# Bias-and-sum exponentials for the softmaxes of phases two and three, with a new issue order

**Profiler page.** How to read it: one execution, slowest core, us unless ns; L and a number is a source line. 1 busy time by engine, 2 the same in 40 slices (tenths; PEclk the granted TensorE clock), 3 DMA queues, 4 the chain that set the end, 5 groups by cost and what they waited for, 6 DMA issues and landing times.

```text
span 1906.7 us, 42716 instructions
## 1 busy us (share of the span) xinstructions
PE 1780.2 (93%) x16352; PEld 1550.3 (81%) x16352; DVE 1566.4 (82%) x4487; ACT 1300.4 (68%) x2400; POOL 605.9 (32%) x473
## 2 busy tenths in 40 slices
PE   6899999999986489999999999999999999999995
PEld 5777878778775278988888888898888888888885
DVE  4488888888885668888888899888888899999985
ACT  3368887787875456666666666666665678887775
POOL 0022222322322323333333333333333333334432
PEclk9799999999997589999999999999999999999998
DMA  4322231221200323222222223322222223333211
GB/s 147 109 68 65 65 102 49 70 75 49 85 24 26 95 79 106 73 73 62 73 73 73 67 68 92 84 73 72 63 73 72 71 72 95 94 95 95 70 56 56
DMA packets 152459, 143.28 MB, mean 75 GB/s; under 512 B 40512, under 2 KB 144064, under 8 KB 152128
## 3 DMA queue, kind: packets, MB, share of 16 engines
q1 hardware_dynamic: 152256, 140.56, 26.7%
HBM read 98.59 MB, written 33.55 MB: 69 GB/s over the span
## 4 chain that ended last, share of the span: by engine, by line
PE 84%; ACT 6%; DVE 5%; issue 2%; DMA 2%; POOL 1%; SPq 0%; ACTq 0%; POOLq 0%; DVEq 0%
PE bank L300 24%; PE bank L302 23%; PE bank L301 23%; PE bank L991 3%; PE bank L540 2%; PE bank L675 1%; ACT ur L601 1%; ACT xr L601 1%; PE bank L547 1%; PE bank L686 1%; PE bank L1147 1%; DVE big L768 1%; DVE sm L763 1%; PE bank L874 1%; PE bank L1034 1%
## 5 line engine op out<-in xcount | busy, mean ns | idle before, releaser
L1210 ACT ACTIVATE bank<-bank,ffb 128x512 f32<-128x512 f32 x384 | 253.7, 661 | 344.4 <-PE bank L302 343.0
L300 PE MATMUL bank<-f_h,ws_h 128*128 128x256 f32 (+1 forms) x1600 | 469.1, 293 | 3.0 <-DVE f_l L554 1.9
L302 PE MATMUL bank<-f_h,ws_l 128*128 128x256 f32 (+1 forms) x1600 | 456.1, 285 | 0.0
L301 PE MATMUL bank<-f_l,ws_h 128*128 128x256 f32 (+1 forms) x1600 | 455.8, 285 | 0.0
L1293 DVE TENSOR_TENSOR ws_l<-bank,ws_h 128x512 fp32r<-128x512 f32 x384 | 263.2, 686 | 119.0 <-ACT ws_h L1217 118.4
L300 PE MATMUL bank<-xt_h,f_h 128*128 128x512 f32 x768 | 308.7, 402 | 9.1 <-DVE ws_l L1293 9.0
L300 PEld LDWEIGHTS bank<-f_h,ws_h 128*128 128x128 f32 x1600 | 302.0, 189 | 16.6 <-DVE f_l L554 3.9
L301 PEld LDWEIGHTS bank<-f_l,ws_h 128*128 128x128 f32 x1600 | 303.1, 189 | 12.3
L302 PEld LDWEIGHTS bank<-f_h,ws_l 128*128 128x128 f32 x1600 | 302.4, 189 | 3.0
L301 PE MATMUL bank<-xt_l,f_h 128*128 128x512 f32 x768 | 301.3, 392 | 0.0
L302 PE MATMUL bank<-xt_h,f_l 128*128 128x512 f32 x768 | 299.6, 390 | 0.0
(11 more groups left out here) (204 smaller groups left out, 3883.9 us busy)
## 6 DMA issues: line engine op xcount, KB each, us to landing
xr<-xs SPq DMA_DIRECT2D x48, 512.0 KB, 4.2
big<-xs SPq DMA_DIRECT2D x192, 128.0 KB, 4.3
stage<-w SPq DMA_DIRECT2D x18, 512.0 KB, 5.0
xraw<-x_cols SPq DMA_DIRECT2D x16, 512.0 KB, 4.9
adji<-adj_in SPq DMA_DIRECT2D x64, 128.0 KB, 4.7
big<-big SPq DMA_DIRECT2D x32, 256.0 KB, 5.3
xs<-big SPq DMA_DIRECT2D x16, 512.0 KB, 2.9
xs<-u2b SPq DMA_DIRECT2D x16, 512.0 KB, 2.9
```

Of the source, the lines that this page charges most:

```text
L300: pe.matmul(out_ap, lh, rh, start=first and start, stop=False, skip_group_check=True)
L301: pe.matmul(out_ap, lh, rl, start=False, stop=False, skip_group_check=True)
L302: return pe.matmul(out_ap, ll, rh, start=False, stop=last, skip_group_check=True)
L1210: act.activation(bank[:, 4 + f % 2, :], bank[:, 4 + f % 2, :], ACT.Gelu, bias=ffb[:, l * FC + f:l * FC + f + 1]).then_inc(ly["gelu"].sem, 1)
```

**Starting point.**

- time, median of 3: 1907.83 us
- the profiled execution: time: 1908.5 us
- its span: 1906.7 us
- PE (TensorE matmul) busy: 1780.2 us (93%)
- DVE (VectorE) busy: 1566.4 us (82%)
- ACT (ScalarE) busy: 1300.4 us (68%)
- POOL (GpSimd) busy: 605.9 us (32%)
- PE busy in 0 to 20 / 20 to 40 / 40 to 60 us: 6.80 / 16.91 / 14.94 us
- PE busy in 280 to 420 us: 132.58 of 140 us
- PE busy in 600 to 680 us (phase 2 to 3): 43.62 of 80 us
- PE busy in 720 to 1100 us (phase 3): 380.00 of 380 us

**Task.**

```python
x = _layernorm(x + L0(x, adj))   # 8-head masked attention, relu, Wo
x = _layernorm(x + L1(x, adj))   # Wh = x@W; e = leaky(si + sj), masked; softmax(axis=1); leaky(att @ Wh)
x = _layernorm(x + L2(x, adj))   # h = x@W.T+b; (h@attn)@h.T, masked; softmax; elu(att @ h)
x = _layernorm(x + L3(x, adj))   # three times:
#   s = leaky(si + sj + b), masked; h = ln(x + softmax(s) @ x); x = ln(h + gelu(h@W1+b1)@W2 + b2)
```

**Modification.** In phases 1 and 2, VectorE took the row maximum, subtracted it (one 128x256 instruction), ScalarE did one exponential of 128x256, and VectorE summed the rows. Now VectorE writes minus the maximum, and ScalarE does four exponentials of 128x64 with it as a bias, which give the row sums as well; in phase 2 they read PSUM. Phases 0 and 3 to 5 keep their softmaxes. The tables that set the order are new for the whole kernel.

```diff
 # START: first starts of the six phases, and spacing
-    (-4.21, 30.24, 64.68, ...)  ...  (638.76, 664.83, ...)  (1045.65, ...)  (1459.65, ..., 1841.83)
+    (0.00, 34.59, 69.18, ...)   ...  (658.23, 683.54, ...)  (1063.84, ...)  (1478.84, ..., 1860.02)
 # DUE["sync"], phase 0: load of x by columns, of x, of adj, turn of v
-        (-36.07, -2.73, -1.42, 37.69),
+        (-36.18, 19.45, 19.55, 49.06),
 # EXTRA
-    "w_sync": (-40.29, -40.29, -5.84, -5.84, -5.84, 28.60, 28.60, 28.60, 28.60, 62.67, 131.11, 155.89, 224.78, 259.22, 697.43, 697.43, 697.43, 697.43, ...
+    "w_sync": (-36.19, -36.19, -36.19, -36.19, -36.19, -36.19, -36.19, -36.19, -36.19, -36.19, 136.77, 171.36, 187.22, 221.81, 758.89, 758.89, 758.89, 758.89, ...
-    "r_sync": (28.60, 637.90, 739.42),
+    "r_sync": (-36.19, 636.92, 784.20),
-    "w_scalar": (-7.96, -7.96, 13.63, 13.63, ...
+    "w_scalar": (-3.75, -3.75, -3.75, -3.75, ...
-    "w_vector": (-7.25, -7.25, -7.25, 27.20, 27.20, 113.72, 164.15, 216.57, 267.49, 698.46, 698.46, 698.46, 698.46, ...
+    "w_vector": (-2.95, -2.95, -2.95, -2.95, -2.95, 116.70, 152.69, 187.28, 223.20, 761.22, 761.22, 761.22, 761.22, ...
-    "b_vector": (55.91,),
+    "b_vector": (-2.95,),
-    "w_tensor": (1.61, 16.24, 30.23, 36.06, 39.79, 45.48, 49.14, 53.35),
+    "w_tensor": (-0.01, -0.01, -0.01, -0.01, -0.01, -0.01, -0.01, -0.01),
 # l1_scalar
-            act.wait_ge(*l1["e_sub"].at(i, 1))
-            act.activation(en[0][:, :, :], en[0][:, :, :], ACT.Exp).then_inc(l1["e_exp"].sem, 1)
+            act.wait_ge(*l1["e_max"].at(i, 1))
+            for c in range(TT):
+                ins = act.activation(en[0][:, c, :], en[0][:, c, :], ACT.Exp, bias=emx1[:, c:c + 1], accum_out=esm1[:, c:c + 1])
+            ins.then_inc(l1["e_exp"].sem, 1)
 # l1_vector
-            dve.tensor_reduce(emx1[:, :], e[:, :, :], AX_X, ALU.max).then_inc(l1["e_max"].sem, 1)
-            dve.wait_ge(*l1["e_max"].at(i, 1))
-            dve.tensor_tensor(e[:, :, :], e[:, :, :], spread(emx1[:, :]), ALU.subtract).then_inc(l1["e_sub"].sem, 1)
+            dve.tensor_reduce(emx1[:, :], e[:, :, :], AX_X, ALU.max, negate=True).then_inc(l1["e_max"].sem, 1)
             yield
             dve.wait_ge(*l1["e_exp"].at(i, 1))
-            dve.tensor_reduce(esm1[:, :], e[:, :, :], AX_X, ALU.add).then_inc(l1["e_sum"].sem, 1)
-            yield
-            dve.wait_ge(*l1["e_sum"].at(i, 1))
             dve.reciprocal(esm1[:, :], esm1[:, :]).then_inc(l1["e_inv"].sem, 1)
 # l2_scalar
-            act_exp(act, a2, i, en[1])
+            act.wait_ge(*a2["e_max"].at(i, 1))
+            if i:
+                act.wait_ge(*a2["pt_ps"].at(i - 1, 1))
+                act.wait_ge(*l2["ex"].at(i - 1, 4))
+            for t in range(TT):
+                ins = act.activation(en[1][:, t, :], bank[:, 5, t * N:(t + 1) * N], ACT.Exp, bias=emx2[:, t:t + 1], accum_out=esm2[:, t:t + 1])
+            ins.then_inc(a2["e_exp"].sem, 1)
 # l2_vector: the same two removals, and
-            dve_softmax_back(dve, a2, i, e, esm2)
+            dve.wait_ge(*a2["e_exp"].at(i, 1))
+            dve.reciprocal(esm2[:, :], esm2[:, :]).then_inc(a2["e_inv"].sem, 1)
```

More of the change, by code:

```diff
@@ L109 @@
     "gpsimd": (
[L110 to L113, removed]
+        (24.57, 63.92),
+        (95.73, 100.93),
+        (139.03, 161.76),
+        (-37.78, 37.40, 56.71, 59.47, 92.37),
         (-21.35, 33.45, 49.40, 52.21, 83.17),
@@ L117 @@
     "sync": (
-        (-36.07, -2.73, -1.42, 37.69),
+        (-36.18, 19.45, 19.55, 49.06),
         (),
[L120 to L123, removed]
+        (187.23,),
+        (-41.84, -41.74, 24.75, 100.67),
+        (-47.02, -46.92, 7.23, 67.12),
+        (108.42,),
     ),
@@ L140 @@
 EXTRA = {
-    "w_sync": (-40.29, -40.29, -5.84, -5.84, -5.84, 28.60, 28.60, 28.60, 28.60, 62.67, 131.11, 155.89, 224.78, 259.22, 697.43, 697.43, 697.43, 697.43, 1146.31,
-         1171.90, 1197.21, 1222.67),
-    "r_sync": (28.60, 637.90, 739.42),
-    "w_gpsimd": (-1.23,),
-    "w_scalar": (-7.96, -7.96, 13.63, 13.63, 111.64, 162.93, 214.58, 266.78, 697.27, 697.27, 697.27, 697.27, 1149.80, 1175.26, 1200.16, 1226.16),
-    "w_vector": (-7.25, -7.25, -7.25, 27.20, 27.20, 113.72, 164.15, 216.57, 267.49, 698.46, 698.46, 698.46, 698.46, 1147.49, 1174.64, 1200.10, 1228.19),
-    "b_vector": (55.91,),
-    "r_vector": (624.64, 745.75),
-    "w_tensor": (1.61, 16.24, 30.23, 36.06, 39.79, 45.48, 49.14, 53.35),
+    "w_sync": (-36.19, -36.19, -36.19, -36.19, -36.19, -36.19, -36.19, -36.19, -36.19, -36.19, 136.77, 171.36, 187.22, 221.81, 758.89, 758.89, 758.89, 758.89,
+         1189.95, 1215.41, 1240.86, 1266.31),
+    "r_sync": (-36.19, 636.92, 784.20),
+    "w_gpsimd": (24.56,),
+    "w_scalar": (-3.75, -3.75, -3.75, -3.75, 114.74, 150.86, 186.07, 221.68, 762.11, 762.11, 762.11, 762.11, 1193.45, 1218.90, 1244.36, 1269.81),
+    "w_vector": (-2.95, -2.95, -2.95, -2.95, -2.95, 116.70, 152.69, 187.28, 223.20, 761.22, 761.22, 761.22, 761.22, 1191.92, 1217.37, 1242.82, 1268.28),
+    "b_vector": (-2.95,),
+    "r_vector": (642.38, 787.58),
+    "w_tensor": (-0.01, -0.01, -0.01, -0.01, -0.01, -0.01, -0.01, -0.01),
 }
@@ L243, in gnn_kernel @@
         l1 = signals("l1", xt_ps=2, xt_hi=2, xt_lo=2, wh_ps=2, wh_sb=2, s_sb=2, eyes=1, e_ps=1, e_add=1, e_leak=1,
-                     e_max=1, e_sub=1, e_exp=1, e_sum=1, e_inv=1, p_norm=1, agg_ps=1, relu=2, t=2, u=1)
+                     e_max=1, e_exp=1, e_inv=1, p_norm=1, agg_ps=1, relu=2, t=2, u=1)
         l2 = signals("l2", xt_ps=2, xt_hi=2, xt_lo=2, ha_ps=2, ha_sb=2, hr_ps=2, hr_sb=2, ex=4, v=1, u=1)
@@ L247, in gnn_kernel @@
                      f_ps=FC, gelu=FC, g_hi=FC, g_lo=FC, used=FC, hb=2, u2=2, aff=TT, x3=16, u3=1, x2=64)
-        a2, at = (signals(name, e_ps=1, e_add=1, e_max=1, e_sub=1, e_exp=1, e_sum=1, e_inv=1, pt_ps=1, pt_sb=1, agg_ps=1) for name in ("a2", "at"))
+        a2 = signals("a2", e_ps=1, e_max=1, e_exp=1, e_inv=1, pt_ps=1, pt_sb=1, agg_ps=1)
+        at = signals("at", e_ps=1, e_add=1, e_max=1, e_sub=1, e_exp=1, e_sum=1, e_inv=1, pt_ps=1, pt_sb=1, agg_ps=1)
         n0, n1, n2 = (Norm(n) for n in ("n0", "n1", "n2"))
@@ L1088, in l2_vector @@
             dve.wait_ge(*a2["e_ps"].at(i, 1))
-            dve.tensor_reduce(emx2[:, :], s, AX_X, ALU.max).then_inc(a2["e_max"].sem, 1)
-            dve.wait_ge(*a2["e_max"].at(i, 1))
             if i:
-                dve.wait_ge(*a2["pt_ps"].at(i - 1, 1))
-                dve.wait_ge(*a2["e_sum"].at(i - 1, 1))
-            dve.tensor_tensor(e[:, :, :], s, spread(emx2[:, :]), ALU.subtract).then_inc(a2["e_sub"].sem, 1)
+                dve.wait_ge(*a2["e_exp"].at(i - 1, 1))
+            dve.tensor_reduce(emx2[:, :], s, AX_X, ALU.max, negate=True).then_inc(a2["e_max"].sem, 1)
             for q in range(2):
@@ L1102, in l2_vector @@
             yield
-            if i:
-                dve.wait_ge(*l2["ex"].at(i - 1, 4))
-            dve_softmax_back(dve, a2, i, e, esm2)
+            dve.wait_ge(*a2["e_exp"].at(i, 1))
+            dve.reciprocal(esm2[:, :], esm2[:, :]).then_inc(a2["e_inv"].sem, 1)
             u = xf(i)
@@ L1254, in ly_vector @@
                 dve.wait_ge(*a2["pt_ps"].at(G - 1, 1))
-                dve.wait_ge(*a2["e_sum"].at(G - 1, 1))
             else:
```

**After the run.** Slower: a run takes 2.3% more time than it did.

The changed kernel takes 1951.84 us (median of 4 runs, 1950.34 to 1954.44) against 1907.27 us before: a ratio of 1.0227, with a 95% interval of 1.0203 to 1.025, or 44.6 us slower. The profiled execution took 1951.11 us, its span is 1949.3 us, 42.6 us more than before.

What follows compares the result with a forecast made beforehand. The prediction took TensorE to bound the kernel where the softmaxes change. It summed 1907.8 us before, 0 for the softmaxes, +25 for the start and -1 (-8 and +7) between phases 2 and 3 to 1932 us, range 1915 to 1947.

Steps and rivals of the forecast that it cites:

- the late start: Start of phase 0: ten weight units ahead of tile 0 delay its attention product by 30 us, +25 us after catch-up.
- The softmaxes cost and gain nothing: Phases 1 and 2: TensorE doesn't wait for these softmaxes, VectorE and ScalarE have room; 0 us, plus or minus 4.
- the bound of 0.42: Phases 1 and 2, ScalarE: each of four small exponentials takes at most the 0.42 us of the 128x256 one.
- a catch-up of 5: First tiles of phase 0: being thinner, they win back about 5 us of the 30 us delay.
- Between phases 2 and 3: Next block's weights leave the critical stretch, about -8 us, but stop VectorE in phase 3, about +7 us.
- the new order in the steady tiles: Phases 0 to 2 behind the start: no term for the order, only the softmaxes' 0 us, plus or minus 4.

**Why the prediction was wrong.**

The forecast was slower, by 24 us to 1932 us, with a range of 1915 to 1947; it became 44.6 us slower, 1951.84 us. The direction was right, and so was the late start as one cause. The size was wrong, because the loss per tile behind the start was left out.

**The main cause.** The order of the instructions on each engine, from the new tables, costs the whole difference. With the new order and the old softmaxes the kernel took 1953.16 us; with the new softmaxes and the old order 1909.61 us, within 0.2% of before.

**The softmaxes cost and gain nothing: right.** It was argued that no wait of TensorE in phases 0 to 2 was for the softmaxes of phases 1 and 2, and that VectorE and ScalarE had room for the move. The changed softmaxes alone gave a ratio of 1.0004, 0.9989 to 1.0018. An exponential of 128x64 took 0.30 to 0.35 us, within the bound of 0.42 that was set, plus 0.19 to 0.22 us for each read of a row sum, which the forecast had not priced; they overlap, and four with their reads come to 1.3 to 1.4 us in place of one exponential of 0.42. The Trainium skill (ScalarE: Activation LUTs, What ACT_TABLE_LOAD costs) gives about 280 ns plus 0.833 ns an element for an activation with a bias from a tile. By that rule the estimate for 64 elements is 333 ns; the trace has a median of 341 ns from SBUF and 315 from PSUM.

**The start: right in its path, too large in size, and without the clock.** The forecast had tile 0's first product near 55 us and its attention product near 87, 30 us later than before, for +25 us after a catch-up of 5. They came at 49.22 and 82.33 us, the second 24.8 us later than before. At the end of tile 0, at VectorE's last add of the attention output, the lag was 18.6 us, so 6.2 came back, but inside tile 0; behind it the lag went 18.6, 18.9, 19.4, 19.4 over tiles 0 to 3, and rose from there. The sum priced 16 of the ffb products at 1.7 us, as most of them took before; in the new order the first 16 took 3.57 us, with the granted clock at 0.50. Up to the end of tile 0 TensorE was busy 60.55 us for the 502 products that took 49.45 before, at a clock of 0.75 in place of 0.83. With most of the weight steps spread through tile 0 again the kernel took 1938.19 us, 13.7 less.

**Between phases 2 and 3: near in size, not tested alone.** Taking the next block's weights out of that stretch was put at -8 us and their stop of VectorE in phase 3 at +7. By VectorE's last add of a tile, the lag was 41.4 us at tile 15 in phase 0, 36.8 at the same tile in phase 2 (655.76 and 692.56 us), 29.9 at tile 0 of phase 3 (711.39 and 741.33 us) and 39.6 at tile 1 (736.53 and 776.14): -6.9 between the phases, then +9.7. In phase 3 TensorE shows one idle stretch of 8.03 us before its products at 774.63 us, just after VectorE was busy with or waiting for weights from 763.28 to 773.68 us. That the one caused the other is read from the times; the profile names no releaser, and no run moved these weights alone.

**The step that failed: the new order in the steady tiles was put at nothing.** The forecast said that the new order moves the end, but its sum has terms for it only at the start (+25) and between phases 2 and 3 (-1). For phases 0 to 2 it has the softmaxes alone ("I give this 0 us, plus or minus 4 over 16 tiles"), and it gives no reason for leaving out the order there. The tile spacing went from 34.10 to 35.62 us, 22.8 us over 15 tiles, more than the start cost. Entries moved against each other, the store's by 26.5 us, and some pairs changed places. Two of these pairs were found:

- SyncE has the store of phase 2's result ahead of the transfers of v and stands 16 us at its semaphore; TensorE waited 9.9 us for v, in 12 waits. One entry moved by 0.22, so that the two change places, gave 10.3 us back (1941.55 us).
- VectorE has the low halves behind 1.2 us steps of phase 0's softmax; TensorE waited 14.7 us for low halves in place of 2.3. Putting phase 1's two ahead again gave only 3.3 us back (1948.53 us), as phase 2's transposes then waited: 8.6 us in 15 waits were left.

The first of these pairs could have been read from the new tables. The spacing being one period, SyncE's entry for the transfers of v and the one for the store can be taken modulo 34.59: 49.06 becomes 14.47, and the store's 187.23 becomes 14.28, just ahead of it.

Both of these repairs together with the spread weights took 1924.14 us. The other 16.9 us belong to the order too, by the run with the new order alone, but to which pairs of instructions stays open.

The Trainium skill (Perfetto Trace Analysis, Tensor Engine Instruction (MATMUL, LD_WEIGHTS)) says that the execution queues of VectorE, ScalarE and GpSimd are strictly first in, first out. The low half that stood ready at 452.69 us and started at 453.57 behind the subtraction is this in the trace. That SyncE's transfers wait behind another's semaphore is shown by the 16 us at the store.

**What to carry to other kernels.**

A change that comes with a new instruction order is two changes; cost the order as carefully as the arithmetic, and time each alone, as two runs settle it. With a periodic schedule, take every entry modulo the period and list the neighbours that changed places on each engine, first of all where one of the two waits long: here a move of 0.22 past a wait of 16 us was worth 10.3 us. Freed time on an engine that TensorE didn't wait for was worth nothing here (31 us of VectorE), and the delay that was left at the end of tile 0 was kept to the end of the stream. Where work of TensorE moves to a thin stretch, price it at the clock that the trace shows in such stretches.

**What the runs showed that was not expected.**

- An exchange of two entries 0.2 us apart on SyncE cost 10.3 us over 16 tiles, as the one ahead waits 16 us a tile.
- The tiles behind tile 0 absorbed nothing: with the weights spread through tile 0 again, a gain of 10.3 us at tile 0 was still 10.2 at tile 15.
- Of the 18.6 us that the start lost, 11.1 are the same 502 products at a lower granted clock (0.75 against 0.83).
- ScalarE's row sums show as an instruction of their own of 0.19 to 0.22 us on one element a row, for an exponential of 0.30 to 0.35 us.
- With the new softmaxes and the old order, VectorE's last add of the attention output came at 68.36 us for tile 0, 2.4 us before the kernel before, and at 586.76 for tile 15, 4.5 us after it; the medians of the whole kernel are the same within the interval, and the shift wasn't followed.
